# Three raw context buffers, or four, in a slot-attention and mixture-of-experts kernel

## The chip, the core and the metric

The kernel runs on one core of a Trainium2 chip. The metric is the device time of one execution in microseconds, the median of three runs. Engines are named as the profile names them: PE (matmul), PEld (weight load), DVE (VectorE), ACT (ScalarE), POOL (GpSimd), and SP, whose queue issues every DMA of this kernel.

## What is computed

There are 32 batches. Each has 56 slots of 128 numbers (`x`) and a context of 1500 tokens of 128 numbers. The slots attend to the context in three rounds, each round ending in a GRU update, and are added to `x`. Then every token of `x` goes through a layer of eight experts of which its two best count.

```python
Pn = rmsnorm(P, input_norm_w)                       # P: the context
for _ in range(3):
    q = rmsnorm(slots, slot_norm_w) @ Wq.T
    attn = softmax(einsum('bkd,bmd->bkm', q, Pn @ Wk.T) * D ** -0.5, axis=-2)
    attn = attn / (sum(attn, axis=-1) + EPS)
    slots = gru_cell(einsum('bkm,bmd->bkd', attn, Pn @ Wv.T), slots, ...)
x = x + slots
x = x + sum over e of weight[e] * (gelu(layernorm(x) @ w1[e].T) @ w2[e].T)
```

## The kernel before, in words

The 32 batches are worked in four groups of eight (`PAIR = 8`, `NPAIR = 4`). The program has these stages: a **setup** (small weights, all expert weights turned and split, and the eight contexts of group 0 prepared), and then for each group the **attention rounds** (24 steps, three rounds of eight batches), a short **turn** from slots to rows, and the **expert stage** (eight experts of four hidden chunks each). While the expert stage of a group runs, the eight contexts of the next group are prepared beside it. So contexts are prepared in four stretches: the setup and the first three expert stages.

To prepare the context of batch b, six steps follow each other, on four engines:

- SP loads it (`load_ctx`, L293, two DMAs at L301 and L302) into one of the `RAW` buffers of `ctx_raw`, number `b % RAW`; it waits until the batch that used this buffer before has been through the last step (`rows_ready`).
- ACT squares it (`square_ctx`, L653).
- DVE sums the squares (`sum_squares`, L981, "ssq").
- POOL makes the reciprocal root (L868, L869) and multiplies the context by it in place (`multiply_ctx`, L873).
- ACT rounds it to half precision (`rows_hi`, L658, the upper halves).
- DVE subtracts these from it (`rows_lo`, L985, the lower halves), which sets `rows_ready` and frees the buffer.

After that the context is turned: in the setup by PE (L386) with copies by ACT and DVE, later by DMA (`turn_ctx`, L307).

Every engine works its instructions in the order in which the code writes them, and nothing overtakes. In the expert stage the order of DVE for expert e is: hidden chunk (L1262), ssq of batch e+1 (from expert 1 on), two more hidden chunks, the accumulation of the expert before (L1275), a hidden chunk, and the lower halves of batch e; after those of batch 1 follow the statistics, after those of batch 3 the normalizing (L1005) of the next group's `x`. ACT has for each chunk a GELU (L831) and a cast (L827, "hidden"), after the third chunk the upper halves of batch e, and after the fourth the squares of batch e+2. On SP the loads from batch `RAW` on and the turns alternate, each behind its own wait:

```python
for b in range(PAIR):
    if b + RAW < PAIR:
        load_ctx(i + 1, b + RAW)
    turn_ctx(i + 1, b)
```

The first `RAW` contexts of group i+1 are asked for at the head of SP's body for group i, before its attention rounds (L354).

In the setup SP asks for context 0, `x`, the small weights and contexts 1 and 2, for a small transfer of zeros (L332), and for the first two blocks W0 and W1 of the expert weights (`load_weights`, L342). Then for k = 1 to 7 it asks for one context (while there is one) and two more blocks. ACT's order in the setup is, for each k: upper halves of batch k-1, a copy of the batch before, squares of batch k+1, the two weight blocks (L725), a copy (L662).

Of the kernel before, what the change touches and what calls it, by code (L numbers as in the profile page):

```python
# [27 lines left out]
RT = PW // ROWS  # L28
STEPS = ITERS * PAIR
GSTEPS = ITERS * NG  # L30
RAW = 3
BANK = 512
TILE_TURNS = 2 * BANK // D
CTILES = 2 * CHUNKS // TILE_TURNS
# [15 lines left out]
def slot_attention_moe(nc, x, ctx, wq, wk, wv, wih, whh, bih, bhh, slot_w, input_w, router, w1, w2, out):  # L50
    with ExitStack() as stack:
        def sb(name, shape, dt=F32):
            return stack.enter_context(nc.sbuf_tensor(name, shape, dt))
# [4 lines left out]
        def sem(name):  # L58
            return stack.enter_context(nc.semaphore(name))


        ctx_raw = sb("ctx_raw", [128, RAW, CHUNKS, D])
        ctx_rows = sb("ctx_rows", [128, PAIR, 2, CHUNKS, D], F16)
# [82 lines left out]
        stage_loaded = [sem("stage_loaded0"), sem("stage_loaded1")]  # L146
        ctx_loaded = [sem(f"ctx_loaded{r}") for r in range(RAW)]
        x_loaded, out_stored = sem("x_loaded"), sem("out_stored")
# [48 lines left out]
        def nth(i, per, n):  # L197
            return i * per + n

        def wait(eng, semaphore, value):  # L200
            eng.wait_ge(semaphore, value)
# [79 lines left out]
        def raw_uses(b):  # L281

            return len(range(b % RAW, PAIR, RAW))

        def batch_of(i, b):
            return i * PAIR + b
# [4 lines left out]
        @block.sync  # L291
        def _(sp):
            def load_ctx(j, b):  # L293
                r = b % RAW
                src = ctx[batch_of(j, b):batch_of(j, b) + 1].rearrange("o (p c) d -> p (o c) d", c=CHUNKS)

                if b >= RAW:
                    wait(sp, rows_ready, nth(j, PAIR, b - RAW + 1))
                elif j > 0:
                    wait(sp, rows_ready, nth(j, PAIR, b + RAW * (raw_uses(b) - 1) + 1 - PAIR))  # L300
                sp.dma_start(ctx_raw[0:XDMA_ROWS, r], src[0:XDMA_ROWS]).then_inc(ctx_loaded[r], DMA)  # L301
                sp.dma_start(ctx_raw[XDMA_ROWS:TP, r], src[XDMA_ROWS:TP]).then_inc(ctx_loaded[r], DMA)  # L302

            def turn_ctx(j, b):

                wait(sp, rows_ready, nth(j, PAIR, b + 1))
                sp.dma_start(ctx_cols[:, b].rearrange("p h c d -> p (h c) d"),  # L307
                             ctx_rows[:, b].rearrange("p h c d -> p (h c d)"), transpose=True)\
                    .then_inc(cols_turned[b], DMA)

            def rows_of(t, j):
                return t[j * PAIR:(j + 1) * PAIR].rearrange("(t b) k d -> (b k) t d", b=2)

            load_ctx(0, 0)
            sp.dma_start(x_in[:], rows_of(x, 0)).then_inc(x_loaded, DMA)
            sp.dma_start(wq_sb[:], wq).then_inc(wq_loaded, DMA)
            sp.dma_start(wk_sb[:], wk).then_inc(wk_loaded, DMA)
            sp.dma_start(vec_raw[0:3, :], bih.rearrange("(g d) -> g d", d=D)).then_inc(vec_loaded, DMA)
            sp.dma_start(vec_raw[3:6, :], bhh.rearrange("(g d) -> g d", d=D)).then_inc(vec_loaded, DMA)
            sp.dma_start(vec_raw[6:7, :], slot_w.rearrange("(g d) -> g d", d=D)).then_inc(vec_loaded, DMA)  # L320
            sp.dma_start(vec_raw[7:8, :], input_w.rearrange("(g d) -> g d", d=D)).then_inc(vec_loaded, DMA)
            sp.dma_start(wv_sb[:], wv).then_inc(wv_loaded, DMA)
            sp.dma_start(gru_raw[:, 0:3, :], wih.rearrange("(g p) d -> p g d", p=128)).then_inc(gruw_loaded, DMA)
            sp.dma_start(gru_raw[:, 3:6, :], whh.rearrange("(g p) d -> p g d", p=128)).then_inc(gruw_loaded, DMA)
            sp.dma_start(router_raw[:], router).then_inc(router_loaded, DMA)
            load_ctx(0, 1)
            load_ctx(0, 2)


            zeros = hidden[0:128 - TP, :, :, :].rearrange("p r h w -> p (r h w)")[:, 0:2 * CHUNKS * D]  # L330
            sp.wait_ge(zeros_ready, 1)
            sp.dma_start(ctx_rows[TP:128].rearrange("p b h c d -> p b (h c d)"),  # L332
                         zeros.unsqueeze(1).to_broadcast([128 - TP, PAIR, 2 * CHUNKS * D])).then_inc(pads_filled, DMA)

            def load_weights(t):
                if t >= 2:
                    sp.wait_ge(wtile_turned, t - 1)
                if t < WTILES:
                    src = w1[t].rearrange("(c p) d -> p c d", p=128)
                else:  # L340
                    src = w2[t - WTILES].rearrange("d (c p) -> d c p", p=128)
                sp.dma_start(stage[:, t % 2], src).then_inc(stage_loaded[t % 2], DMA)  # L342

            load_weights(0)
            load_weights(1)
            for k in range(1, PAIR):
                if k + RAW - 1 < PAIR:
                    load_ctx(0, k + RAW - 1)
                load_weights(2 * k)
                load_weights(2 * k + 1)  # L350

            def body(i, more):
                if more:
                    for b in range(RAW):  # L354
                        load_ctx(i + 1, b)
                    wait(sp, x1_ready, nth(i, RT, RT))
                    sp.dma_start(x_in[:], rows_of(x, i + 1)).then_inc(x_loaded, DMA)
# [4 lines that stand above are left out]
                wait(sp, mixed, nth(i, EXPERTS, EXPERTS))  # L362
                sp.dma_start(rows_of(out, i), acc[:]).then_inc(out_stored, DMA)

            sp.wait_ge(pads_filled, DMA)
            for i in range(NPAIR):
                body(i, i < NPAIR - 1)
            sp.wait_ge(out_stored, DMA * (NPAIR + 1))
# [951 lines left out]
```

## Time and profile before

| what | value |
|---|---|
| median of 3 runs | 773.23 us (772.93 to 774.49) |
| the profiled execution's own time | 771.99 us |
| its span, first to last instruction | 770.2 us |
| busy: PE, DVE, ACT, POOL | 610.5, 673.1, 495.0, 503.6 us |
| setup | about 0 to 79 us |
| expert stages beside which contexts are prepared | about 188 to 260, 368 to 440, 548 to 620 us |
| one context | 672.0 KB and 78.0 KB in two DMAs |

The execution takes 1.8 us more than its span. Times in the rows below count from the start of the span. In the timeline a row is: start, duration, engine, line, operation, output and inputs with their shapes, how many, and in brackets the idle time of the engine just before and what ended it.

### The profile page before, as it was taken

How to read it: one execution, taken by the hardware profiler on the slowest of the kernel's cores; microseconds unless marked ns; L12 is line 12 of the kernel's file. 1: busy time of each engine (PE TensorE's matmuls, PEld its weight loads, DVE VectorE, ACT ScalarE, POOL GpSimd, SP SyncE). 2: the span in 40 equal slices, each digit the busy share in tenths (PEclk: the TensorE clock that was granted, in tenths of full speed). 3: DMA queues.
4: the chain of work that ended last, by engine and by line, in shares of the span. 5: the costliest groups of instructions: out<-in, count | busy, mean ns of one | idle time of the engine just before them, and what ended most of it. 6: DMA issues, size and time to landing. Idle time of an engine off the chain costs nothing.

```text
span 770.2 us, 28471 instructions
## 1 busy us (share of the span) xinstructions
PE 610.5 (79%) x12300; PEld 527.4 (68%) x12300; DVE 673.1 (87%) x1382; ACT 495.0 (64%) x972; POOL 503.6 (65%) x426
## 2 busy tenths in 40 slices
PE   2565799985777699995667789997687779998797
PEld 1455799983455699994345679996455579998475
DVE  4777899997999989998899789998799889998665
ACT  2666467764777467764787457765587736775575
POOL 5884488876576288886576378886485648887100
PEclk9876999996889899998999899999699889999799
DMA  9673300000786900000495730000097620000000
GB/s 191 144 192 104 82 3 4 5 4 12 150 175 122 193 25 6 3 4 14 88 203 129 150 96 3 4 4 3 15 207 161 118 55 3 4 4 4 1 1 14
DMA packets 89928, 52.05 MB, mean 68 GB/s; under 512 B 75907, under 2 KB 84755, under 8 KB 89803
## 3 DMA queue, kind: packets, MB, share of 16 engines
q1 hardware_dynamic: 89803, 50.23, 30.4%
q8 instruction: 97, 1.59, 0.8%
q14 instruction: 28, 0.23, 0.1%
HBM read 30.29 MB, written 0.92 MB: 41 GB/s over the span
## 4 chain that ended last, share of the span: by engine, by line
DVE 47%; PE 17%; issue 15%; ACT 9%; POOL 6%; DMA 5%; SPq 1%; DVEq 0%; POOLq 0%; ACTq 0%
DVE score_ps L1143 8%; DVE ctx_rows L985 5%; PE score_ps L532 5%; DVE soft L1138 5%; DVE top L1132 5%; DVE inv_sum L1190 4%; DMA ctx_raw<-in_ctx_dram 3%; DVE hidden L1262 3%; DVE rden L1153 2%; DVE ssq L981 2%; ACT hidden L827 2%; PE upd_ps L519 2%; DVE npre L1169 2%; PE score_ps L519 2%; POOL ctx_raw L873 1%
## 5 line engine op out<-in xcount | busy, mean ns | idle before, releaser
L928 POOL TENSOR_TENSOR attn<-soft,attn 125x672 f16<-125x672 f32 x96 | 140.7, 1468 | 43.4 <-ACT attn L761 43.4
L532 PEld LDWEIGHTS score_ps<-w_t,hidden 128*128 128x128 f16 x1536 | 103.0, 105 | 94.2 <-DVE hidden L1262 80.0
L532 PE MATMUL score_ps<-w_t,hidden 128*128 128x128 f16 x1536 | 118.2, 233 | 57.0 <-DVE hidden L1262 56.7
L944 POOL TENSOR_TENSOR soft<-soft,rden 125x672 f32<-125x672 f32 x88 | 115.6, 1313 | 57.8 <-DVE rden L1153 57.8
L456 PE MATMUL score_ps<-qk,ctx_cols 128*128 128x56 f16 x3456 | 109.3, 190 | 10.9 <-DVE rden L1153 6.8
L456 PEld LDWEIGHTS score_ps<-qk,ctx_cols 128*128 128x128 f16 x3456 | 100.8, 97 | 12.0 <-issue 10.8
L873 POOL TENSOR_TENSOR ctx_raw<-ctx_raw,ctx_rstd 125x1536 f32<-125x1536 f32 x32 | 102.8, 3214 | 2.3
L761 ACT CAST attn<-soft 125x672 f16<-125x672 f32 x96 | 71.2, 745 | 44.1 <-POOL soft L944 41.9
L774 ACT ACTIVATE soft<-soft 125x672 f32<-125x672 f32 x96 | 73.0, 761 | 33.3 <-DVE soft L1138 33.0
L985 DVE TENSOR_TENSOR ctx_rows<-ctx_raw,ctx_rows 125x1536 f16<-125x1536 f32 x32 | 80.7, 2522 | 8.4 <-ACT ctx_rows L658 8.3
L1132 DVE TENSOR_REDUCE top<-score_ps 125x12 f32<-125x672 f32 x96 | 79.2, 825 | 5.5 <-PE score_ps L456 5.4
L470 PE MATMUL upd_ps<-attn,ctx_rows 126*128 126x56 f16 x2304 | 77.5, 189 | 7.1 <-DVE h L1185 3.8
L1143 DVE TENSOR_REDUCE score_ps<-soft 125x12 f32<-125x672 f32 x96 | 81.6, 850 | 1.4 <-ACT soft L774 0.9
L1138 DVE TENSOR_TENSOR soft<-score_ps,top 125x672 f32<-125x672 f32 x96 | 81.4, 848 | 0.3 <-issue 0.2
L470 PEld LDWEIGHTS upd_ps<-attn,ctx_rows 126*128 126x128 f16 x2304 | 75.3, 97 | 8.3 <-ACT attn L761 6.6
L869 POOL TENSOR_TENSOR ctx_rstd<-ctx_ms,mhalf 125x12 f32<-125x12 f32 x32 | 72.8, 2273 | 2.5
L653 ACT ACTIVATE ctx_cols<-ctx_raw 125x1536 f32<-125x1536 f32 x32 | 47.7, 1489 | 21.4 <-DMA ctx_raw<-in_ctx_dram 21.4
L981 DVE TENSOR_REDUCE ssq<-ctx_cols 125x12 f32<-125x1536 f32 x32 | 55.6, 1739 | 2.7 <-ACT ctx_cols L653 2.6
L1262 DVE TENSOR_TENSOR hidden<-score_ps,hidden 128x448 f16<-128x448 f32 x64 | 37.9, 616 | 20.1 <-ACT hidden L827 20.0
L744 ACT ACTIVATE gates<-gru_ps,half_rz 128x112 f32<-128x112 f32 x88 | 26.4, 351 | 44.4 <-PE gru_ps L511 44.4
L868 POOL TENSOR_TENSOR ctx_ms<-ssq,ssq_eps 125x12 f32<-125x12 f32 x32 | 8.2, 256 | 70.9 <-DVE ssq L981 70.7
L519 PE MATMUL upd_ps<-ycols,w_t 128*128 128x448 f16 x192 | 54.3, 402 | 0.0
(157 smaller groups left out, 1397.5 us busy)
## 6 DMA issues: line engine op xcount, KB each, us to landing
ctx_raw<-in_ctx_dram SPq DMA_DIRECT2D x32, 672.0 KB
soft<-in_L_ffn_w_dram SPq DMA_DIRECT2D x16, 256.0 KB, 4.7
ctx_raw<-in_ctx_dram SPq DMA_DIRECT2D x32, 78.0 KB
x_in<-in_x_dram SPq DMA_DIRECT2D x4, 224.0 KB, 3.1
out_dram<-acc SPq DMA_DIRECT2D x4, 224.0 KB, 2.9
ctx_cols<-ctx_rows SPq DMA_TRANSPOSE x24, 7.4
soft<-in_L_xattn_gru_wih_dram SPq DMA_DIRECT2D x1, 192.0 KB, 3.9
soft<-in_L_xattn_gru_whh_dram SPq DMA_DIRECT2D x1, 192.0 KB, 4.5
```

The costliest lines, as they stand in the source:

```text
L456: mm = pe.matmul(score_ps[:, 2 * (s % 2) + c // HALF, o:o + SLOTS], ctx_cols[:, b, cp, c, :], qk[:, g, qp, (b % GROUP) * SLOTS:(b % GROUP ...
L470: pe.matmul(upd_ps[:, gs % 2, o:o + SLOTS], ctx_rows[0:TPE, b, cp, c, :], attn[0:TPE, s % 3, HI, c, :], start=(s % GROUP == 0 and c == 0 a ...
L519: mm = pe.matmul(up_home(n), w1_t[:, wp, e, c * D:(c + 1) * D], ycols16[:, yp, :], start=(k == 0), stop=(k == 2))
L532: mm = pe.matmul(score_ps[:, 2 + e % 2, t * D:(t + 1) * D], hidden[:, n % HRING, hp, t * ROWS:t * ROWS + D], w2_t[:, wp, e, c * D:(c + 1) ...
L774: nc.scalar.activation(soft[0:TP, n % 4], soft[0:TP, n % 4], ACT.Exp, scale=1.0 / QK_UP)\
L873: nc.gpsimd.tensor_tensor(rows, rows, ctx_rstd[0:TP, b % 2].unsqueeze(2).to_broadcast([TP, CHUNKS, D]), ALU.mult).then_inc(ctx_scaled, 1)
L928: nc.gpsimd.tensor_tensor(attn[0:TP, s % 3, LO], soft[0:TP, s % 4], attn[0:TP, s % 3, HI], ALU.subtract).then_inc(attn_ready, 1)
L944: nc.gpsimd.tensor_tensor(a, a, rden[0:TP, s % 2].unsqueeze(2).to_broadcast([TP, CHUNKS, SLOTS]), ALU.mult).then_inc(soft_ready, 1)
L985: nc.vector.tensor_tensor(ctx_rows[0:TP, b, LO], ctx_raw[0:TP, b % RAW], ctx_rows[0:TP, b, HI], ALU.subtract).then_inc(rows_ready, 1)
L1132: nc.vector.tensor_reduce(top[0:TP, n % 2], banks(n), AX_X, ALU.max).then_inc(max_ready, 1)
L1138: nc.vector.tensor_tensor(soft[0:TP, n % 4].rearrange("p (h c) k -> p h c k", h=2), banks(n), tops, ALU.subtract).then_inc(shift_ready, 1)
L1143: nc.vector.tensor_reduce(den_home(s, 0), soft[0:TP, s % 4], AX_X, ALU.add).then_inc(den_ready, 1)
```

## The change

`RAW` goes from 3 to 4: one more buffer and semaphore, and `b % RAW`, `raw_uses` and the waits that are worked out from `RAW` change with it. The setup's two written-out loads become a loop, so that context 3 is asked for there with contexts 1 and 2. At the head of each later group four contexts are asked for.

```diff
-RAW = 3
+RAW = 4
...
-            load_ctx(0, 1)
-            load_ctx(0, 2)
+            for b in range(1, RAW):
+                load_ctx(0, b)
```

PE, DVE, ACT and POOL keep their order of instructions. On SP's queue two places move. The first is the setup, from contexts 1 and 2 (`ctx_raw`) over the zeros (`ctx_rows<-hidden`) to the first expert weights (`soft<-in_L_ffn_w_dram`). Before:

```order
14 L301 DMA ctx_raw<-in_ctx_dram 112x1536
15 L302 DMA ctx_raw<-in_ctx_dram 13x1536
16 L301 DMA ctx_raw<-in_ctx_dram 112x1536
17 L302 DMA ctx_raw<-in_ctx_dram 13x1536
18 L332 DMA ctx_rows<-hidden 3x8x3072
19 L342 DMA soft<-in_L_ffn_w_dram 128x4x128 x2
20 L301 DMA ctx_raw<-in_ctx_dram 112x1536
21 L302 DMA ctx_raw<-in_ctx_dram 13x1536
22 L342 DMA soft<-in_L_ffn_w_dram 128x4x128 x2
```

And with the change:

```order
14 L301 DMA ctx_raw<-in_ctx_dram 112x1536
15 L302 DMA ctx_raw<-in_ctx_dram 13x1536
16 L301 DMA ctx_raw<-in_ctx_dram 112x1536
17 L302 DMA ctx_raw<-in_ctx_dram 13x1536
18 L301 DMA ctx_raw<-in_ctx_dram 112x1536
19 L302 DMA ctx_raw<-in_ctx_dram 13x1536
20 L332 DMA ctx_rows<-hidden 3x8x3072
21 L342 DMA soft<-in_L_ffn_w_dram 128x4x128 x2
22 L301 DMA ctx_raw<-in_ctx_dram 112x1536
23 L302 DMA ctx_raw<-in_ctx_dram 13x1536
24 L342 DMA soft<-in_L_ffn_w_dram 128x4x128 x2
```

Context 3 now stands ahead of the zeros and of W0 and W1. The later loads keep their places and their waits, each with the context after the one that it had, and the last of them falls away, so that W10 to W15 have no context ahead of them.

The second place is SP's queue in an expert stage, from the load of `x` on (`ctx_cols<-ctx_rows` are the turns); the rows of the change follow those of before, where five loads alternate with turns:

```order
41 L357 DMA x_in<-in_x_dram 112x4x128
42 L301 DMA ctx_raw<-in_ctx_dram 112x1536
43 L302 DMA ctx_raw<-in_ctx_dram 13x1536
44 L307 DMA_TRANSPOSE ctx_cols<-ctx_rows 128x24x128
...
54 L301 DMA ctx_raw<-in_ctx_dram 112x1536
55 L302 DMA ctx_raw<-in_ctx_dram 13x1536
56 L307 DMA_TRANSPOSE ctx_cols<-ctx_rows 128x24x128 x4
57 L363 DMA out_dram<-acc 112x4x128
```

```order
42 L357 DMA x_in<-in_x_dram 112x4x128
43 L301 DMA ctx_raw<-in_ctx_dram 112x1536
44 L302 DMA ctx_raw<-in_ctx_dram 13x1536
45 L307 DMA_TRANSPOSE ctx_cols<-ctx_rows 128x24x128
...
52 L301 DMA ctx_raw<-in_ctx_dram 112x1536
53 L302 DMA ctx_raw<-in_ctx_dram 13x1536
54 L307 DMA_TRANSPOSE ctx_cols<-ctx_rows 128x24x128 x5
55 L363 DMA out_dram<-acc 112x4x128
```

Four loads alternate with turns now; the first, which waits for batch 0's lower halves as before, is of context 4 in place of 3.

## Rows read from the trace of the kernel before

**Rows 1.** The page's chain of work that ended last: shares of the span by line.
```profile
DVE score_ps L1143 8%; DVE ctx_rows L985 5%; PE score_ps L532 5%; DVE soft L1138 5%; DVE top L1132 5%; DVE inv_sum L1190 4%; DMA ctx_raw<-in_ctx_dram 3%; DVE hidden L1262 3%; DVE rden L1153 2%; DVE ssq L981 2%; ACT hidden L827 2%; PE upd_ps L519 2%; DVE npre L1169 2%; PE score_ps L519 2%; POOL ctx_raw L873 1%
```

**Rows 2.** ACT's waits for contexts (us, times): setup, first, second, third expert stage.
```profile
  ACT ctx_cols L653: 6.9, 3
...
  ACT ctx_cols L653: 5.3, 4
...
  ACT ctx_cols L653: 4.6, 4
...
  ACT ctx_cols L653: 4.6, 3
```

**Rows 3.** The first expert stage: us, busy PE, PEld, DVE, ACT, POOL; clock, DMA share, GB/s.
```profile
188.00:260.00 72.00, 54.56 (x536) 39.58 (x535) 65.20 (x108) 54.11 (x88) 42.32 (x23) 0.83 0.71 137
```

**Rows 4.** Timeline of ACT, first expert stage: the squares of batch 3.
```profile
203.51 1.48 ACT L653 ACTIVATE ctx_cols<-ctx_raw 125x1536 f32<-125x1536 f32 x1 [2.63 <-DMA ctx_raw<-in_ctx_dram]
```

**Rows 5.** Timeline of DVE, first expert stage, experts 1 to 3 and 6.
```profile
205.92 0.62 DVE L1262 TENSOR_TENSOR hidden<-upd_ps,hidden 128x448 f16<-128x448 f32 x1 [0.38 <-ACT hidden L827]
206.46 1.74 DVE L981 TENSOR_REDUCE ssq<-ctx_cols 125x12 f32<-125x1536 f32 x1
...
210.75 1.75 DVE L985 TENSOR_TENSOR ctx_rows<-ctx_raw,ctx_rows 125x1536 f16<-125x1536 f32 x1
212.97 0.63 DVE L1262 TENSOR_TENSOR hidden<-upd_ps,hidden 128x448 f16<-128x448 f32 x1 [0.48 <-ACT hidden L827]
...
217.54 0.62 DVE L1262 TENSOR_TENSOR hidden<-upd_ps,hidden 128x448 f16<-128x448 f32 x1 [0.18 <-ACT hidden L827]
218.08 4.26 DVE L985 TENSOR_TENSOR ctx_rows<-ctx_raw,ctx_rows 125x1536 f16<-125x1536 f32 x1
...
246.47 0.62 DVE L1262 TENSOR_TENSOR hidden<-upd_ps,hidden 128x448 f16<-128x448 f32 x1 [0.27 <-ACT hidden L827]
247.02 4.18 DVE L985 TENSOR_TENSOR ctx_rows<-ctx_raw,ctx_rows 125x1536 f16<-125x1536 f32 x1
```

**Rows 6.** Timeline of POOL: multiplies of batches 3, 4, 7 (first stage), 3 (second).
```profile
210.92 4.19 POOL L873 TENSOR_TENSOR ctx_raw<-ctx_raw,ctx_rstd 125x1536 f32<-125x1536 f32 x1
...
217.97 2.75 POOL L873 TENSOR_TENSOR ctx_raw<-ctx_raw,ctx_rstd 125x1536 f32<-125x1536 f32 x1
...
246.83 2.75 POOL L873 TENSOR_TENSOR ctx_raw<-ctx_raw,ctx_rstd 125x1536 f32<-125x1536 f32 x1
...
389.91 4.00 POOL L873 TENSOR_TENSOR ctx_raw<-ctx_raw,ctx_rstd 125x1536 f32<-125x1536 f32 x1
```

**Rows 7.** Timeline of DVE, second (two rows) and third expert stage (one).
```profile
392.60 0.62 DVE L1262 TENSOR_TENSOR hidden<-upd_ps,hidden 128x448 f16<-128x448 f32 x1 [1.30 <-ACT hidden L827]
...
399.09 3.54 DVE L1005 TENSOR_SCALAR normed<-x_in,mv,row_rstd 112x128 f32<-112x128 f32 x4
...
565.66 0.62 DVE L1262 TENSOR_TENSOR hidden<-upd_ps,hidden 128x448 f16<-128x448 f32 x1 [0.63 <-ACT hidden L827]
```

**Rows 8.** Two microseconds of the setup: us, clock, DMA share, GB/s.
```profile
12.00:14.00 2.00, 1.00 1.02 262
```

**Rows 9.** Timeline of PE, setup: the turn of the first expert weights.
```profile
23.33 1.94 PE L567 MATMUL score_ps<-ident,soft 128*128 128x128 f32 x8 [4.80 <-DMA soft<-in_L_ffn_w_dram]
```

**Rows 10.** Timeline of ACT, setup: upper halves of batch 1, squares of batch 6.
```profile
27.79 1.47 ACT L658 CAST ctx_rows<-ctx_raw 125x1536 f16<-125x1536 f32 x1 [0.20 <-POOL ctx_raw L873]
...
52.31 1.48 ACT L653 ACTIVATE ctx_cols<-ctx_raw 125x1536 f32<-125x1536 f32 x1 [1.64 <-DMA ctx_raw<-in_ctx_dram]
```

**Rows 11.** Timeline of POOL, setup: the multiply of batch 2.
```profile
30.35 3.31 POOL L873 TENSOR_TENSOR ctx_raw<-ctx_raw,ctx_rstd 125x1536 f32<-125x1536 f32 x1
```

**Rows 12.** Timeline of DVE, setup: the lower halves of batches 1 and 5.
```profile
29.30 1.76 DVE L985 TENSOR_TENSOR ctx_rows<-ctx_raw,ctx_rows 125x1536 f16<-125x1536 f32 x1 [1.25 <-ACT ctx_rows L658]
...
59.64 3.03 DVE L985 TENSOR_TENSOR ctx_rows<-ctx_raw,ctx_rows 125x1536 f16<-125x1536 f32 x1 [1.99 <-ACT ctx_rows L658]
```

## The prediction, made before the change was run

> **What bounds the kernel now.** I first read the chain of waits, then who waited for contexts, then the stage where that happens, engine by engine. The chain [rows 1] gives the transfer of contexts 3% of the span, some 23 us. That share is what a fourth buffer seems to be for, but it only says that the chain passes through these transfers, not that all of it would close up without them. The waits themselves are smaller [rows 2]: ACT's squares waited 6.9 us in the setup and 5.3, 4.6 and 4.6 us in the three expert stages that prepare contexts, 14.5 us in those three. The longest kind is the first of a stage: batch 3's context is asked for when batch 0 frees its buffer, and ACT stands 2.63 us before its squares [rows 4].
>
> But ACT is not the engine that fills this stage. DVE is busy for 65.20 of 72 us, ACT for 54.11 [rows 3]. So I follow DVE. Behind ACT's 2.63 us its next hidden chunk waited only 0.38 us [rows 5]: DVE had other work. In all three stages I look for what DVE lost, and for a second thing in the same rows. DVE's lower halves (L985) take 1.75 us or about 4.2 us, and POOL's multiply (L873) 2.75 us or about 4.2 us, and at each meeting one of the two is long [rows 5, 6]. At 210.75 DVE starts 0.17 us ahead of POOL and takes 1.75, POOL 4.19. At 217.97 POOL starts 0.11 us ahead and takes 2.75, DVE 4.26. Whoever comes first runs alone and the other waits for its end. Batch 3's lower halves end 1.62 us after POOL's multiply (218.08 + 4.26 = 222.34 against 217.97 + 2.75 = 220.72). I call this the lock. It is decided by tenths of a microsecond, and it is worth 4.2 - 1.75 = 2.4 us of DVE.
>
> **Expert stages, first.** With four buffers batch 3's context is there from before the attention rounds, and contexts 4 to 7 are each asked for one expert earlier than needed now. All of ACT's context waits here should go. What does DVE get of them?
>
> - It arrives at batch 2's lower halves 0.38 us earlier, at 210.37, and still ahead of POOL. POOL waits until they end, one step of 1.67 us later (DVE's next row starts about 0.08 us before an end), so its multiply ends at 212.04 + 2.72 = 214.76 in place of 215.11 [rows 5, 6].
> - The next hand-off is POOL's. From the end of its multiply to DVE's third hidden chunk of the next expert lie ACT's upper halves, a GELU and a cast: 217.54 - 215.11 = 2.43 us. So this chunk cannot start before 214.76 + 2.43 = 217.19. DVE, without its waits of 0.38, 0.48 and 0.18, would be there at 216.50 and now waits 0.69 us for ACT, on POOL's account and no longer on the DMA's.
> - The chunk takes a step of 0.54, so the lower halves of batch 3 want the lock at 217.73. POOL, free at 214.76, needs the root first (215.34 to 217.97 was 2.63 us) and starts at 217.43. POOL wins, as it did before. DVE ends at 217.43 + 2.75 + 1.62 = 221.80 against 222.34. The gain is **0.5 us**.
> - Experts 4 and 5 begin behind the same kind of stall, with every other engine caught up, and lose the lock as before; a context that is there sooner buys nothing. At expert 6 DVE waited 0.27 us and then lost the lock by 0.19 us [rows 5, 6]. Without the wait it arrives at 246.75 against POOL's 246.83 and wins, narrowly. That spares 2.4 us and then makes POOL, ACT and DVE late by the same 2.43 us path in expert 7, so I book **0.5 us**.
>
> **Expert stages, second and third.** In the second DVE waited 1.30 us behind the DMA before batch 4's ssq, and later its normalizing stood behind POOL, 3.54 us in place of about 1.1 [rows 7]. Without the 1.30 us POOL's multiply of batch 3 still ends at 389.91 + 4.00 = 393.91 [rows 6], the third chunk starts at 393.91 + 2.43 = 396.34, and POOL, starting at 393.93 + 2.63 = 396.56, now takes the lock before the lower halves at 396.88. They end at 396.56 + 2.75 + 1.62 = 400.93, the normalizing about 1.1 later at 402.0, against 402.63: **0.6 us** of the 1.30. In the third, DVE's wait of 0.63 us lies before the first hand-off, and I book **0.6 us**. The three stages together give 2.2 us.
>
> **Setup.** Here the change costs. The extra context, 750 KB (768,000 bytes), stands ahead of the first expert weights, and the engines of the DMA were full: at 262 GB/s [rows 8] it takes 2.9 us. PE had waited 4.80 us for W0, until 23.33 [rows 9], and would now wait until about 26.3. ACT works W0, W1 and a copy before the upper halves of batch 1, which had only 0.20 us to spare [rows 10], so these move from 27.79 to about 30.5, and the lower halves of batch 1 from 29.30 to about 32.0 [rows 12]. There they meet POOL's multiply of batch 2, which does not depend on W0 and starts at 30.35 [rows 11]; undisturbed it ends at 33.10. The lower halves end at 33.10 + 1.62 = 34.72 in place of 31.06: **3.7 us later**. This holds for any delay of W0 between about 1 and 4 us, since the lock rounds it up. What follows hangs on it: SP's next context waits for these lower halves, W4 and W5 stand behind it, and every later k follows.
>
> Some comes back. The squares of batch 6 no longer wait 1.64 us [rows 10], so POOL's multiply of batch 6 comes earlier than the lower halves of batch 5, which stood behind it for 3.03 - 1.75 = 1.28 us [rows 12]. POOL must first end batch 5's multiply, so I take 0.9 of the 1.28. The setup is longer by 3.7 - 0.9 = 2.8 us.
>
> **Edits booked at nothing.** Two more DMA issues before W0 cost SP under a microsecond and are covered by the full DMA queue. One more context at the head of three attention rounds is covered by those rounds; nothing there waits for a context. The turns keep their order; none stands behind a later load than now.
>
> **The sum.** 2.8 - 2.2 = +0.6 us on 771.99 us, the profiled execution, which is 772.6. The median shown is 773.23, 1.24 above that execution, so the forecast is **773.8 us**. About 0.2% (1.5 us) is what a measurement of this kernel can tell from no change, and this lies within it. Bounds: the setup is between -0.9 (W0's delay falls on nothing) and +5 (the lock is lost once more at batch 2); the expert stages are between +2.4 (one lock that is now won is lost) and -14.5 (every wait of ACT comes back).
>
> The Trainium skill, "DMA: Bandwidth & Descriptors", section "Rules for kernel authors", says to issue a transfer early, compute, and wait for it late. By that rule alone this change can only gain, the whole 14.5 us. The trace speaks against that here: of 2.63 us of ACT's wait DVE lost 0.38, and an early transfer has W0 behind it.
>
> **Rivals.**
>
> - *DVE's locks turn.* Taking away its waits of 0.18 to 1.30 us lets DVE come first at two more meetings, 2.4 us each. Then +2.8 - 2.2 - 4.8 = -4.2, or 769.0. For it: locks were decided by 0.11 and 0.19 us. Against it: whoever is early hands the next wait on through POOL. Chance 0.18.
> - *All waits come back.* +2.8 - 14.5 = -11.7, or 761.5. For it: the chain's 3%. Against it: DVE's 65.20 of 72. Chance 0.03.
> - *The setup hides its delay.* If W0 had something to spare that I do not see, -0.9 - 2.2 = -3.1, or 770.1. Against it: the 4.80 us wait and the 0.20 us of slack. Chance 0.08.
> - *Slower: the setup loses a second lock.* With everything 3.7 us late, POOL's multiply of batch 3 follows from batch 1's lower halves (ssq 1.7, root 2.7) and starts near 39.2, just when I expect the lower halves of batch 2. If POOL is first these end 2.7 us later, of which some 2.3 reach the end: +2.9, or 776.1. It is decided by whether PE's turn of batch 1 and ACT behind it end before about 39.2. Chance 0.23.
>
> **How the numbers follow.** My own case has 0.48; its range, a few tenths on each booking, is 772.3 to 775.3, of which I put 0.38 within 0.2% and 0.10 slower. Faster: 0.18 + 0.03 + 0.08 = 0.29. Slower: 0.23 + 0.10 = 0.33. Within 0.2%: 0.38. The range from 768.8 to 777.0 takes in the first, third and fourth rival with a little on each side and leaves out the 0.03 and the tails.
>
> **What would show it.** Right: ACT's waits for contexts are gone in the expert stages, its upper halves (L658) of batch 3 wait for POOL's multiply instead, and the lower halves of batch 3 still take about 4.2 us; the three stages are each 0.5 to 1 us shorter. In the setup, PE's first weights come near 26 us, batch 1's lower halves end near 34.7, and the first scores come 2 to 4 us later than at 79.4. Wrong: an expert stage shorter by over 2 us, with fewer long lower halves, or a setup that ends where it did.

## The result

The changed kernel took 776.05 us (median of 20 runs, 772.15 to 780.37) against 772.72 us for the kernel before, measured beside it (20, 769.0 to 779.25): ratio 1.0042, 95% interval [1.0025, 1.0058], slower by about 3.2 us. Two later measurements of the same kernel gave 1.0003 [0.9974, 1.0032] and 1.0021 [0.9994, 1.0048]. The three together, weighted by their intervals, are 1.0030 [1.0017, 1.0043], some 2.3 us. The forecast of 773.8 us lay 2.25 us below the first median, and the range held it. The sign was not the likeliest one: the forecast put 0.38 on no difference and 0.33 on slower.

The profiled execution took 775.07 us with a span of 773.2, against 771.99 and 770.2. To see where its 3.0 us are I cut both spans at the same rows of DVE: the start of the lower halves (L985) of a group's batch 0 and of its batch 7. Between these lie the expert stage; between batch 7 and the next group's batch 0 lies what I call a **stretch of rounds** (a group's attention rounds with the ends of the stages around them).

| us | before | after | difference | predicted |
|---|---|---|---|---|
| start to batch 7 (setup) | 74.97 | 75.81 | +0.8 | +2.8 |
| three expert stages | 58.89, 58.55, 58.76 | 57.22, 57.12, 57.14 | -4.7 | -2.2 |
| stretches of rounds, first to third | 121.13, 120.15, 121.90 | 121.11, 124.16, 124.41 | +6.5 | 0 |
| batch 7 of the last group to the end | 155.85 | 156.23 | +0.4 | 0 |

So the sum came out near the forecast although its parts did not: setup and expert stages are 2.0 and 2.5 us below what I had booked, and the rounds, booked at nothing, are 6.5 above.

**The context waits are gone from the expert stages.** In the chain of waits of the changed kernel the 3% for contexts of [rows 1] is no longer among the lines; a transfer of expert weights stands there with 4%, and the share of L985 fell from 5% to 4%.

```profile
DVE score_ps L1143 8%; PE score_ps L532 5%; DVE soft L1138 4%; DVE top L1132 4%; DVE inv_sum L1190 4%; DMA soft<-in_L_ffn_w_dram 4%; DVE ctx_rows L985 4%; DVE hidden L1262 3%; POOL ctx_raw L873 3%; DVE ssq L981 3%; DVE rden L1153 2%; POOL ctx_rstd L869 2%; PE upd_ps L519 2%; PE score_ps L456 2%; DVE npre L1169 2%
```

ACT's waits in the changed kernel (us, times, longest), first those of the setup, then those of the first expert stage; they answer to [rows 2]:

```profile
ACT ctx_cols L653 <- DMA ctx_raw<-in_ctx_dram: 4.4, 1, 4.4
...
ACT ctx_rows L658 <- POOL ctx_raw L873: 2.7, 2, 1.4
```

The 4.4 us are those for the very first context. In all three expert stages L653 waits for nothing; the upper halves (L658) wait for POOL in its place, 2.7, 1.4 and 2.9 us.

**Batch 3 still loses the lock, batch 6 now wins it.** The timeline of the changed kernel, first expert stage: first DVE, then POOL, then ACT. It answers to [rows 4 to 6].

```profile
217.88 0.62 DVE L1262 TENSOR_TENSOR hidden<-upd_ps,hidden 128x448 f16<-128x448 f32 x1 [0.75 <-ACT hidden L827]
218.42 3.98 DVE L985 TENSOR_TENSOR ctx_rows<-ctx_raw,ctx_rows 125x1536 f16<-125x1536 f32 x1
...
246.71 1.74 DVE L985 TENSOR_TENSOR ctx_rows<-ctx_raw,ctx_rows 125x1536 f16<-125x1536 f32 x1
...
218.03 2.75 POOL L873 TENSOR_TENSOR ctx_raw<-ctx_raw,ctx_rstd 125x1536 f32<-125x1536 f32 x1
...
246.88 4.19 POOL L873 TENSOR_TENSOR ctx_raw<-ctx_raw,ctx_rstd 125x1536 f32<-125x1536 f32 x1
...
215.48 1.47 ACT L658 CAST ctx_rows<-ctx_raw 125x1536 f16<-125x1536 f32 x1 [1.23 <-POOL ctx_raw L873]
```

DVE waits 0.75 us for ACT before the third chunk (0.69 was worked out), and ACT had waited for POOL. POOL takes the lock 0.39 us ahead of batch 3 (0.30 was worked out). At batch 6 DVE is 0.17 us ahead and takes 1.74 us instead of 4.18.

**The setup is late where it was to be, and then catches up at one lock.** The timeline of the changed kernel: PE's first expert weights, DVE's lower halves of batches 1, 5, 6 and 7, POOL's multiplies of batches 2 and 7.

```profile
27.20 1.94 PE L567 MATMUL score_ps<-ident,soft 128*128 128x128 f32 x8 [8.78 <-DMA soft<-in_L_ffn_w_dram]
...
32.87 1.76 DVE L985 TENSOR_TENSOR ctx_rows<-ctx_raw,ctx_rows 125x1536 f16<-125x1536 f32 x1 [0.96 <-ACT ctx_rows L658]
...
63.63 1.91 DVE L985 TENSOR_TENSOR ctx_rows<-ctx_raw,ctx_rows 125x1536 f16<-125x1536 f32 x1 [1.99 <-ACT ctx_rows L658]
69.91 1.76 DVE L985 TENSOR_TENSOR ctx_rows<-ctx_raw,ctx_rows 125x1536 f16<-125x1536 f32 x1 [0.86 <-ACT ctx_rows L658]
75.81 1.76 DVE L985 TENSOR_TENSOR ctx_rows<-ctx_raw,ctx_rows 125x1536 f16<-125x1536 f32 x1 [0.96 <-ACT ctx_rows L658]
...
30.23 2.75 POOL L873 TENSOR_TENSOR ctx_raw<-ctx_raw,ctx_rstd 125x1536 f32<-125x1536 f32 x1
...
69.97 4.31 POOL L873 TENSOR_TENSOR ctx_raw<-ctx_raw,ctx_rstd 125x1536 f32<-125x1536 f32 x1
```

W0 comes at 27.20 instead of 23.33 [rows 9] (about 26.3 was worked out). Batch 1's lower halves end at 34.63 (34.72 was worked out), but not by the lock: POOL's multiply of batch 2 ends at 32.98, and DVE had waited for ACT until about then anyway. Batch 5's end at 65.54 against 62.67 [rows 12], 2.9 us late, which is the term of the sum. Then DVE is at batch 6 0.06 us before POOL. In the kernel before POOL had been first there:

```profile
67.48 3.93 DVE L985 TENSOR_TENSOR ctx_rows<-ctx_raw,ctx_rows 125x1536 f16<-125x1536 f32 x1 [1.36 <-ACT ctx_rows L658]
74.97 1.76 DVE L985 TENSOR_TENSOR ctx_rows<-ctx_raw,ctx_rows 125x1536 f16<-125x1536 f32 x1 [0.37 <-ACT ctx_rows L658]
```

That one lock gave 2.2 us back, and only 0.8 of the 2.9 are left at batch 7.

**The rounds, where I had booked nothing.** In the second stretch PE stops in the middle of the score products (L456) of one step, after 28 of 36, and waits for nothing that the profile shows ("issue"). It does so in both kernels. The timeline of PE, kernel before:

```profile
272.86 0.89 PE L456 MATMUL score_ps<-qk,ctx_cols 128*128 128x56 f16 x28
274.69 0.37 PE L456 MATMUL score_ps<-qk,ctx_cols 128*128 128x56 f16 x8 [0.94 <-issue]
...
276.26 0.47 PE L474 MATMUL upd_ps<-attn,ones 126*128 126x56 f16 x12
...
277.19 1.09 PE L456 MATMUL score_ps<-qk,ctx_cols 128*128 128x56 f16 x36
278.12 0.90 PE L500 MATMUL gru_ps<-h,wh_t 128*128 128x112 f32 x6
```

The same instructions in the changed kernel:

```profile
272.66 0.89 PE L456 MATMUL score_ps<-qk,ctx_cols 128*128 128x56 f16 x28
276.21 0.37 PE L456 MATMUL score_ps<-qk,ctx_cols 128*128 128x56 f16 x8 [2.66 <-issue]
...
277.80 0.74 PE L474 MATMUL upd_ps<-attn,ones 126*128 126x56 f16 x12
...
279.48 1.84 PE L456 MATMUL score_ps<-qk,ctx_cols 128*128 128x56 f16 x36
281.15 0.90 PE L500 MATMUL gru_ps<-h,wh_t 128*128 128x112 f32 x6
```

The stall is 2.66 us in place of 0.94, and behind it the same matmuls take 0.74 for 0.47 and 1.84 for 1.09. The windows show both, and the DMA beside them (us, busy PE, granted clock, DMA share, GB/s; a packet counts whole where it begins, so that a share can pass 1). Kernel before:

```profile
270.00:272.00 2.00, 2.00 (x61) 1.00 0.53 148
272.00:274.00 2.00, 1.75 (x68) 1.00 0.04 11
```

Changed kernel:

```profile
270.00:272.00 2.00, 2.00 (x56) 1.00 1.07 240
272.00:274.00 2.00, 1.53 (x53) 1.00 0.87 211
274.00:276.00 2.00, 0.00 (x0) 1.00 0.07 15
276.00:278.00 2.00, 1.79 (x43) 0.94 0.03 8
278.00:280.00 2.00, 2.00 (x48) 0.50 0.00 0
```

The burst of four contexts at the head of the rounds keeps the DMA engines full some 2 us longer, PE stands still for a whole window right after it, and then the granted clock is 0.50 (1.2 GHz) for a while. From PE's restart to the next L500 it is 281.15 - 276.21 = 4.94 us against 278.12 - 274.69 = 3.43, so the stall cost 1.7 and the clock behind it 1.5 of the 4.0 us of this stretch. The kernel before had a time at the lower clock here too, but ahead of this step (0.63 and 0.52 in the windows from 266 to 270 us). Over the whole second stretch its granted clock was 0.94, against 0.92, 0.90 and 0.92 in three profiles of the change.

What does PE wait for? The DMA view has two queues of their own for instructions, q8 and q14. The profile's page of either kernel shows for them (packets, MB, share of 16 engines):

```profile
q8 instruction: 97, 1.59, 0.8%
q14 instruction: 28, 0.23, 0.1%
```

The view does not say which engine a packet is for. But PE's 12300 matmuls and 12300 weight loads are 86% of the 28471 instructions, and q8 carries 1.59 of the 1.82 MB, 87%: q8 is PE's queue. Single packets can be placed by narrow windows. In the changed kernel, from 267.0 to 273.5 (first two lines) and from 273.5 to 274.0 (last two):

```profile
q1 hardware_dynamic: 302, 1.51, 99.6%
q14 instruction: 1, 0.01, 0.4%
...
q1 hardware_dynamic: 22, 0.07, 55.1%
q8 instruction: 1, 0.02, 15.2%
```

For 6.5 us the contexts filled the engines to 99.6% and no q8 packet began; one came as they ran out, and PE went on 2.2 to 2.7 us after it had begun. In the kernel before the packet began between 272.0 and 272.5 and PE went on at 274.69, again 2.2 to 2.7 us later. The regularity holds throughout: the twelve profiles have 26 issue stalls of PE of over 0.5 us, and each ends 2.4 to 3.0 us after a q8 packet began. My theory is therefore: **PE's next instructions wait behind the contexts.**

### The profile page after: what moved, and what is told of

It reads as the page before. It is cut to its first block, busy times and chain, and to the rows that moved or that the text cites. A ratio compares the mean times of both kernels' runs of the same rounds, so it can differ in the third digit from the quotient of the medians.

```text
span 773.2 us, 28471 instructions
## 1 busy us (share of the span) xinstructions
PE 608.5 (79%) x12300; PEld 525.7 (68%) x12300; DVE 665.2 (86%) x1382; ACT 494.3 (64%) x972; POOL 501.2 (65%) x426
## 3 DMA queue, kind: packets, MB, share of 16 engines
q8 instruction: 97, 1.59, 0.8%
## 4 chain that ended last, share of the span: by engine, by line
DVE 45%; PE 18%; issue 15%; POOL 9%; ACT 8%; DMA 4%; SPq 1%; DVEq 0%; POOLq 0%; ACTq 0%
DVE score_ps L1143 8%; PE score_ps L532 5%; DVE soft L1138 4%; DVE top L1132 4%; DVE inv_sum L1190 4%; DMA soft<-in_L_ffn_w_dram 4%; DVE ctx_rows L985 4%; DVE hidden L1262 3%; POOL ctx_raw L873 3%; DVE ssq L981 3%; DVE rden L1153 2%; POOL ctx_rstd L869 2%; PE upd_ps L519 2%; PE score_ps L456 2%; DVE npre L1169 2%
## 5 line engine op out<-in xcount | busy, mean ns | idle before, releaser
L456 PE MATMUL score_ps<-qk,ctx_cols 128*128 128x56 f16 x3456 | 110.2, 190 | 12.5 <-DVE rden L1153 6.4
L456 PEld LDWEIGHTS score_ps<-qk,ctx_cols 128*128 128x128 f16 x3456 | 101.9, 98 | 13.6 <-issue 12.7
L985 DVE TENSOR_TENSOR ctx_rows<-ctx_raw,ctx_rows 125x1536 f16<-125x1536 f32 x32 | 75.3, 2353 | 7.6 <-ACT ctx_rows L658 7.5
L744 ACT ACTIVATE gates<-gru_ps,half_rz 128x112 f32<-128x112 f32 x88 | 26.3, 350 | 48.1 <-PE gru_ps L511 48.1
L519 PE MATMUL score_ps<-ycols,w_t 128*128 128x448 f16 x192 | 53.8, 400 | 0.0
L658 ACT CAST ctx_rows<-ctx_raw 125x1536 f16<-125x1536 f32 x32 | 47.5, 1484 | 9.4 <-POOL ctx_raw L873 9.4
```

What stands on the lines that cost most here:

```text
L456: mm = pe.matmul(score_ps[:, 2 * (s % 2) + c // HALF, o:o + SLOTS], ctx_cols[:, b, cp, c, :], qk[:, g, qp, (b % GROUP) * SLOTS:(b % GROUP ...
L985: nc.vector.tensor_tensor(ctx_rows[0:TP, b, LO], ctx_raw[0:TP, b % RAW], ctx_rows[0:TP, b, HI], ALU.subtract).then_inc(rows_ready, 1)
```

## The experiments

Theory A says just that: the burst at the head of a group's rounds delays PE's instructions. Theory B puts the loss into the setup (context 3 ahead of the first weights). Theory C is chance: locks and stalls fall anew in every execution. Theory E, later, credits the fourth buffer itself with a gain in the expert stages. The runs named here came in three series, each with the kernel before on the same chip.

**burst**: the kernel before, with one more context at the head of the rounds, into a buffer that nobody reads. Its extra transfer does no part of the computation.

```diff
                     for b in range(RAW):
                         load_ctx(i + 1, b)
...
+                    sp.dma_start(spare_raw[0:XDMA_ROWS], src[0:XDMA_ROWS]).then_inc(spare_loaded, DMA)
+                    sp.dma_start(spare_raw[XDMA_ROWS:TP], src[XDMA_ROWS:TP]).then_inc(spare_loaded, DMA)
```

> The kernel before with three buffers, and at the head of each group's attention rounds one more context (750 KB) is loaded into a spare buffer that nobody reads; setup and expert stages are untouched. Theory A (burst): the fourth context keeps the DMA engines full longer just when PE needs its next instructions; PE stands still in 'issue' (0.94 us before, 2.66 us after the change, in the rounds of group 1) and then runs at the halved clock. Then the rounds of groups 1 and 2 (from the lower halves of batch 7 to those of the next batch 0: 120.2 and 121.9 us before, 124.2 and 124.4 after the change) become 122 to 125 us each here too, and the whole takes 775.5 to 780 us. Theory B (setup): the loss comes from W0 standing behind context 3; this kernel has no such order, so it takes 771.5 to 774 us, as before. Theory C (chance): the rounds came out long because everything before them had moved; then nothing that depends on the bytes shows and it takes 771.5 to 774 us.

Measured: 1.0018 [0.9991, 1.0045]; second and third stretch 123.43 and 122.66 us (before 120.15, 121.90), two issue stalls of 1.31 and 1.28 us in the second. The direction is A's, and the median of 775.67 us lies at the low end of A's range; the ratio alone does not tell it from nothing.

**late**: the change, with context 3 of a later group asked for at the end of the rounds.

```diff
-                    for b in range(RAW):
+                    for b in range(RAW - 1):
                         load_ctx(i + 1, b)
                     wait(sp, x1_ready, nth(i, RT, RT))
+                    load_ctx(i + 1, RAW - 1)
```

> The changed kernel, but at the head of a group's rounds only contexts 0 to 2 are asked for; context 3 is asked for at the end of the rounds, just ahead of the next x. Theory A (burst): the rounds of groups 1 and 2 go back to 120 to 122 us, the three expert stages keep the 57.1 to 57.2 us between the lower halves of batch 0 and batch 7 (58.6 to 58.9 before), the setup keeps its 0.8 us; 776.05 less 4 to 6.5 is 769.5 to 772 us, faster than before. Theory B (setup): nothing changes against the changed kernel, 775 to 777 us. Theory C (chance): anywhere, with rounds that do not follow the bytes.

Measured: 1.0005 [0.9985, 1.0025], 773.85 us. The stall in the second stretch is gone and the stretch is 120.99 us; the third, 123.76, is as long as in the change. The expert stages are 57.12, 57.15 and 57.14 us. The loss of the change is not seen here, but neither is the gain that A had forecast (769.5 to 772 us).

**behind** and **both**: the setup's context 3 behind W0 and W1; in *both* also the edit of *late*.

```diff
-            for b in range(1, RAW):
+            for b in range(1, RAW - 1):
                 load_ctx(0, b)
...
             load_weights(0)
             load_weights(1)
+            load_ctx(0, RAW - 1)
             for k in range(1, PAIR):
```

> The changed kernel, but in the setup context 3 is asked for behind the zeros, W0 and W1; the heads of the later groups keep their four contexts. PE's first weights come near 23.3 us again (27.2 in the changed kernel) and the lower halves of batch 1 end near 31 in place of 34.6. Theory A (burst): the rounds stay at about 124 us; only the setup gains, first scores at 76 to 79 us in place of 80.2; 772.5 to 775 us. Theory B (setup): this takes the loss away, 770 to 772.5 us.

> The changed kernel with both edits: context 3 of the setup behind W0 and W1, and context 3 of each later group asked for at the end of the rounds. Theory A (burst): setup 1 to 4 us shorter than in the changed kernel, rounds as before the change, expert stages at about 57.2 us: 766.5 to 770.5 us, faster than both kernels. Theory B (setup): as the kernel with the setup edit alone, 770 to 772.5 us.

Measured: *behind* 1.0020 [0.9994, 1.0046], setup 77.56 us; *both* 1.0013 [0.9990, 1.0036], setup 80.02. Putting the weights first did not shorten the setup: its lower halves of batches 1 and 2 now took 3.80 and 4.31 us (3.67 and 4.31 in *both*), so it lost other locks. Both missed what A had forecast for them (772.5 to 775 and 766.5 to 770.5 us; measured 775.17 and 775.42), and as the setup was not shortened they do not try theory B either. What speaks against B are the paced kernels below: their setup is the change's, and they are faster than the change. *behind* is also the one kernel with four contexts at the head whose second stretch was short (121.75 us, stall 1.20); the last table of this section comes back to it.

Single stretches move by 1 to 2 us from profile to profile, so the second series repeats the change and raises the dose.

**again**: the changed kernel, unedited.

> The changed kernel once more, for a second profile of it and a ratio beside the next two. Theory A (the longer burst of loads at the head of the first rounds of a group keeps TensorE's instruction fetch waiting): the stretches from the start of the last lower halves of one group to that of the first of the next add up to 3 to 7 us more than the 241.3 of groups 0 and 1... of the kernel before (121.13 for group 0, 120.15 and 121.90 for the next two), and almost all of it in the second and third; a stall named issue of over 2 us on TensorE between 270 and 285 us again. Theory C (chance; each execution draws its stalls and locks anew): the three stretches differ from the first profile of this kernel by as much as that did from before, and the stall is elsewhere or under 1.5 us.

Measured: 1.0003 [0.9974, 1.0032]; second stretch 124.80 us with a stall of 3.20 us, third 122.28. The stall is at the same place as before, after 28 of 36 products:

```profile
274.18 0.89 PE L456 MATMUL score_ps<-qk,ctx_cols 128*128 128x56 f16 x28
278.27 0.37 PE L456 MATMUL score_ps<-qk,ctx_cols 128*128 128x56 f16 x8 [3.20 <-issue]
```

So the second stretch is A's, repeated; the third is not.

**dose**: the kernel before with four extra loads of two thirds of a context each; the third and fourth wait until the first two have landed.

```diff
+                    for b in range(4):
+                        if i > 0 or b >= 2:
+                            sp.wait_ge(spare_loaded, 2 * DMA * (4 * i + (b & 2)))
...
+                        sp.dma_start(spare_raw[0:XDMA_ROWS, b % 2], src[0:XDMA_ROWS, 0:CHUNKS - 4]).then_inc(spare_loaded, DMA)
+                        sp.dma_start(spare_raw[XDMA_ROWS:TP, b % 2], src[XDMA_ROWS:TP, 0:CHUNKS - 4]).then_inc(spare_loaded, DMA)
```

> The kernel before (three buffers) with 2.7 contexts' worth of extra loads into spare buffers at the head of the rounds of the second and the third group, nothing waits for them but SP. Theory A: the DMA engines are full for some 10 us longer than before at the head of the two groups, TensorE's instruction fetch waits behind them, and the second and third stretch are 4 to 10 us longer each than in the kernel before: 781 to 793 us, ratio 1.010 to 1.026. Theory C: the loads touch nothing, ratio 1.000 plus or minus 0.002, the two stretches at 120 to 122.5 us.

Measured: 1.0049 [1.0024, 1.0074], 778.21 us. Loads that no engine reads make the kernel slower. The stretches are 125.22 and 123.85 us, 5.1 and 2.0 longer than before's; A's bounds held for the second, the third and the sum (781 to 793) fell below them. The place is the same once more, and in the windows the DMA is full until 278 and PE still from there (us, busy PE, clock, DMA share, GB/s):

```profile
276.00:278.00 2.00, 0.61 (x24) 1.00 0.93 242
278.00:280.00 2.00, 0.02 (x1) 0.64 0.17 49
280.00:282.00 2.00, 2.00 (x20) 0.50 0.46 96
```

PE's timeline there:

```profile
279.98 0.53 PE L465 MATMUL score_ps<-qk,ctx_cols 128*128 128x56 f16 x8 [3.37 <-issue]
```

**paced**: the change, its four head loads spread over the rounds.

```diff
                     for b in range(RAW):
+                        wait(sp, h_ready, nth(i, GSTEPS, 2 * b + 2))
                         load_ctx(i + 1, b)
```

> The change with the four loads of a later group's head spread over its attention rounds: each waits for the second, fourth, sixth and eighth update of the slots of the group. Theory A: no issue stall at the head, the stretches of rounds back at 120 to 122 us, the expert stages kept at 56 to 57.5 us: 768 to 771.5 us, faster than the kernel before by 0.2 to 0.6 per cent, the ratio 0.994 to 0.998. Theory C: as the change, 1.002 to 1.006. If the loads meet the instruction fetch in their new places as well, stalls named issue stand there, of under 1.5 us each, and the time is that of before.

Measured: 0.9988 [0.9965, 1.0011], 774.35 us, above A's 768 to 771.5; second and third stretch 122.40 and 121.88, no stall of over 0.5 us between 268 and 282 us, one of 0.56 us at 162 and three of 0.58 to 1.00 us after 290; expert stages 57.11, 57.50, 57.14. Its setup took 78.59 us though its code is the change's: POOL won batch 6.

The third series sets the change, the paced change and the same pacing on three buffers side by side.

**third** (the change once more), **paced4** (*paced* once more) and **paced3**, which is *paced* with

```diff
-RAW = 4
+RAW = 3
```

> The changed kernel a third time, beside the two paced ones. Theory A: ratio 1.001 to 1.005, a stall named issue of over 2 us on TensorE between 272 and 280 us, at the last eight score products of the same step as in its other two profiles, and the second stretch of rounds at 124 to 125 us. Theory C: ratio 0.999 to 1.001 and no such stall.

> The change with its four loads of a later group's head spread over the rounds, once more. Theories A and E: ratio 0.997 to 0.9995 again, no stall named issue of over 1 us between 268 and 282 us, expert stages at 57.1 to 57.6 us, 1 to 2 us faster than with three buffers. Theory C: 1.002 to 1.004.

> The kernel before with its three buffers, only the three loads at the head of a later group's rounds spread over the rounds (behind the second, fourth and sixth update of the slots). Theory A: without a burst at the head no stall named issue of over 1 us between 268 and 282 us, the two later stretches of rounds at 120 to 122 us, the expert stages with three buffers as before (their mean 57.5 to 58.8 us): ratio 0.998 to 1.000. Theory E (the fourth buffer itself gives about 0.6 us per expert stage and costs nothing but the burst): this kernel is 1 to 2 us slower than the next one. Theory C: no difference between the two, both at the ratio of the change, 1.002 to 1.004.

Measured: *third* 1.0021 [0.9994, 1.0048], *paced4* 0.9986 [0.9964, 1.0008], *paced3* 1.0008 [0.9989, 1.0026]. The second stretches are 124.29, 121.10 and 120.07 us. The stall is in *third* and in neither of the others. *paced3* lies just above A's bound of 1.000, and its third stretch took 122.58 us. Pacing has a price in the first stretch: 122.02, 121.86 and 122.76 us in *paced*, *paced4* and *paced3*, with short issue stalls (up to 0.89 us) in each, against 120.97 to 121.29 without a stall in the kernel before and the change. The timeline of *third*: PE at its stall, then the lock of batch 6 in its setup (DVE, then POOL).

```profile
276.82 0.89 PE L456 MATMUL score_ps<-qk,ctx_cols 128*128 128x56 f16 x28
280.90 0.53 PE L456 MATMUL score_ps<-qk,ctx_cols 128*128 128x56 f16 x8 [3.19 <-issue]
...
70.24 4.12 DVE L985 TENSOR_TENSOR ctx_rows<-ctx_raw,ctx_rows 125x1536 f16<-125x1536 f32 x1 [1.16 <-ACT ctx_rows L658]
...
70.00 2.75 POOL L873 TENSOR_TENSOR ctx_raw<-ctx_raw,ctx_rstd 125x1536 f32<-125x1536 f32 x1
```

PE in *paced4* at the same place: all 36 products in one row, at full clock.

```profile
278.65 1.09 PE L457 MATMUL score_ps<-qk,ctx_cols 128*128 128x56 f16 x36
280.37 0.92 PE L512 MATMUL gru_ps<-upd,wx_t 128*128 128x112 f32 x6 [0.62 <-DVE upd L1195]
```

**What the ten runs say together.** Runs of the change in the last two series have a mean of 775.57 us (24 runs), the paced change 773.47 (24): 2.1 us less, with an interval of 1.2 either way. So the four loads in one burst are what makes the change slower, and not the setup, which the paced change shares. Against the kernel before the paced change is 0.9987 [0.9971, 1.0003] over its two series, which is not told from no difference. It beats the change, and I found no version that surely beats the kernel before.

The dose by itself does not order the second stretch quite: *burst* and *behind*, with four contexts, lie between. What orders the stall is when the instruction packet comes. It is the 28th of q8's 97 packets in every kernel, and PE's program is the same in all. The table sets the packet's time (by windows of half a microsecond) against the start of the score products of the step that stalls.

| kernel | contexts at the head | packet begins, against the step's start (us) | issue stall in the step (us) | second stretch (us) |
|---|---|---|---|---|
| paced, paced4, paced3 | 0 | 2.3 to 3.7 before | none | 122.40, 121.10, 120.07 |
| late, both | 3 | 1.6 to 2.5 before | none (*both*: 1.10 in the step before) | 120.99, 121.61 |
| before | 3 | 0.4 to 0.9 before | 0.94 | 120.15 |
| burst | 4 | 0 to 0.5 before | 1.28 | 123.43 |
| behind | 4 | 0.4 before to 0.1 after | 1.20 | 121.75 |
| the change, three profiles | 4 | 0.8 to 1.3, 1.3 to 1.8, 1.2 to 1.7 after | 2.66, 3.20, 3.19 | 124.16, 124.80, 124.29 |
| dose | 5.7 | 1.3 to 1.8 after | 3.37 | 125.22 |

The later the packet, the longer the stall, as far as windows of half a microsecond can tell. The time since the packet before says nothing by itself: it is about 7 us in *paced* too, where no burst runs and the packet is still early for PE. In *behind* PE ran at the lower clock before that step (0.59 and 0.56 from 270 to 274 us) and came to it later, so the packet was less late for it. The rows for two ends of the table, *paced4* from 275.0 to 275.5, and *third* from 278.0 to 278.5 us (the steps begin at 278.65 and 276.82):

```profile
q8 instruction: 1, 0.02, 15.4%
```

```profile
q8 instruction: 1, 0.02, 12.7%
```

## Why the prediction was right in its sum and wrong in its parts

That the total came within 2.3 us is luck: parts that were off by -2.0 and -2.5 us met one that was off by +6.5.

- **The step that failed** is the one booked at nothing: "One more context at the head of three attention rounds is covered by those rounds; nothing there waits for a context." Nothing there waits for a context, but PE waits for its own instructions, which share the DMA engines with the contexts. In three profiles of the change the second stretch was 4.0 to 4.7 us longer than before's, by a stall and by a lower clock after it. The clue was in the trace of the kernel before: an issue stall of 0.94 us soon after the load burst had left the engines. I had listed who waits for a context and not who else uses the engines that bring it.
- The third stretch was 2.5, 0.4 and 1.3 us longer than before's in the three profiles, but its issue stall was there before (1.66 us) and did not grow (1.70, 0.97, 1.73). *late* has three contexts there and took 123.76 us. I put nothing on it; its cause is open. In the first stretch the same burst gave no issue stall and 120.97 to 121.29 us against 121.13; why it costs nothing there was not tried.
- **The setup, +2.8**: the end of batch 1's lower halves was right to a tenth of a microsecond, though W0 came 0.9 us later than I had worked out and the lock I put there was not met; at batch 5 2.9 us were left. What is left at batch 7 hangs on batch 6's lock. The change's setup ran in six profiles (the change three times, *late*, *paced*, *paced4*): 75.81, 76.63 and 76.64 us where DVE won batch 6, and 78.34, 78.59 and 80.49 where POOL did. Their mean is 77.75, which is 2.78 above the 74.97 of the profile I started from. But the old setup took 77.89, 77.23 and 78.26 us in *burst*, *dose* and *paced3*: with the 74.97 its mean is 77.09. The real price is nearer 0.7 us, with a scatter of 1 to 2 us in each group, so that it is not told from nothing. I worked out a delay against one execution that was the quickest of its four. The prediction's sign that the first scores come 2 to 4 us after 79.4 us failed: they came at 80.23.
- **The expert stages, -2.2**: the places worked out were right (in the first stage waits handed on through POOL, batch 3 lost, batch 6 won; in the second batch 3 lost, 3.96 us in place of 1.75), and the sizes by those profiles were too small, -4.7, -3.9 and -3.4 us in the three of the change. Each stage is 1.4 to 1.7 us shorter in the first of these, not the 0.5 to 1 of the prediction's sign. It is not that DVE lost fewer locks: lower halves of over 3 us number 4, 2 and 3 in the three stages before and 3, 3 and 3 after. Between batch 0 and batch 7 of the first stage they take 2.7 us less and DVE waits 1.1 us more; in the second they take 2.2 us more, but the normalizing takes 2.4 us less and DVE waits 1.1 us less. Part of that is again the profile of before: over all kernels, 24 stages with four buffers took 57.32 us on average and 12 with three took 57.95. That is 0.63 us each, with an interval of 0.7 either way, and 1.9 in all, near the 2.2 and not surely told from nothing. Theory E, tested by *paced4* against *paced3*, came out at 1.5 us by their means with an interval of 1.6 either way: its direction, and not settled.
- **The rivals.** "All waits come back" did not happen: ACT's 14.5 us of waits are gone and the three stages are 4.7 us shorter, with the chain's 3% gone to other lines. "The setup loses a second lock", the rival for slower, gave 776.1 us and so nearly the measured time, but it did not happen: batch 2's lower halves took 1.76 us in the profile of the result. The time matched by another cause. "DVE's locks turn" did not happen either, as many long lower halves stand in the stages as before; and the setup did not hide its delay, as W0 came 3.9 us and batch 5's lower halves 2.9 us late.

The Trainium skill, "SBUF — State Buffer", section "SBUF: two separate sides", says of the pair of ports that DVE and GpSimd share that the one that starts first has it for its whole instruction and the other is blocked. The rows agree: 1.76 us against 4.31 where DVE was 0.06 us ahead, 4.12 against 2.75 where POOL was 0.24 us ahead.

## What to carry to other kernels

Before a load is moved or added, ask not only who waits for it but what else travels on the same engines at that time; an "issue" stall of the matmul engine that follows a burst of loads is a warning, and loads that are needed late can be spread by a wait on progress instead of being sent in one burst. Where engines meet at a lock, a sum made from one profiled execution carries the luck of that execution: take two or three profiles, or the spread of the same stage in several kernels, before a term of 1 to 3 us is believed. And a forecast whose total is right is no evidence for its terms.

## What the runs showed of the hardware

PE's instruction packets come late when loads fill the DMA engines: in the three profiles of the change and in *dose* the same packet began 0.8 to 1.8 us after the start of PE's step, in the paced kernels 2.3 to 3.7 us before it, and where PE stood it went on 2.2 to 3.0 us after the packet began. They are delayed, not shut out: in the change the q8 packet before it began between 266.5 and 267.0 us, with the engines at a share of 1.00. Four contexts in a row gave stalls of 2.66, 3.20 and 3.19 us, loads that nobody reads gave 3.37. The Trainium skill, "Runtime: NRT & Kernel Launch", section "Instruction fetch mechanics", says that each engine fetches its instructions in blocks through a DMA queue of its own while it works on the block before, and that this is mostly hidden. The trace agrees with the "mostly": 97 q8 packets came in the profile of the change, and PE has two issue stalls of over 0.5 us in it. Behind the burst it was not hidden, 2.66 us.

The stall has a second cost: after it the granted clock was 0.50 (the 1.2 GHz level) where the same matmuls in the kernel before ran at 1.00, 1.84 us for 1.09. In all four profiles where PE stood 2.66 us or longer the clock fell close to the end of the stall (0.50 to 0.62 in a window just behind it); behind the stalls of 0.94, 1.20 and 1.28 us at this step it stayed at 1.00. And one lock, decided by 0.06 us in one profile and by 0.24 in another, parts the setups of the same code: 75.8 to 76.6 us where DVE had it, 78.3 to 80.5 where POOL had.
